# The transposition of the next group's row maxima, three steps later in the walk of a core turn

## What was changed

When the units of the second half of the next group, and three more, have been put in the list, `maxrows` of that half is inserted into what is left of the walk: before, in front of it in the turns that have a group after next, and otherwise behind two steps; now behind three steps in every turn. The list is built as it goes, so the units behind that point are placed anew.

```diff
             if units == min(NU - NU0 + RING, len(walk1)):
-                walk2.insert(0 if next2 else min(2, len(walk2)), ("maxrows", 1, 1))
+                walk2.insert(min(3, len(walk2)), ("maxrows", 1, 1))
             continue
```

## What the kernel has to compute

```python
def _local_causal_attention(q, k, v):
    ...
    scores = jnp.einsum('bhqd,bhkd->bhqk', qh, kh) * hd ** (-0.5)
    causal = jnp.tril(jnp.ones((S, S), dtype=bool))
    scores = jnp.where(causal, scores, jnp.float32(-1000000000.0))
    attn = jax.nn.softmax(scores, axis=-1)
    out = jnp.einsum('bhqk,bhkd->bhqd', attn, vh)
...
out = g * mem_out + (1.0 - g) * local_out
return out @ w_o.T
...
x = x + 0.5 * _L0_ffn_ref(_layernorm(x, axis=-1), ...)
x = x + _L0_attn_ref(_layernorm(x, axis=-1), ...)
x = x + 0.5 * _L0_ffn_ref(_layernorm(x, axis=-1), ...)
```

## Where the time went without the edit

| what | before |
|---|---|
| time, median of 3 runs | 1235.66 us (1235.07 to 1236.49) |
| the profiled execution's own time | 1237.17 us |
| its span | 1235.4 us |
| TensorE (PE) busy | 1210.9 us, 98% of the span |
| VectorE (DVE) busy | 818.0 us, 66% |
| ScalarE (ACT) busy | 612.6 us, 50% |
| GpSimd (POOL) busy | 404.6 us, 33% |
| shares of the chain that ended last | PE 83%, DVE 10%, issue 3%, ACT 2% |

### One profiled run, no edit

One profiled execution on the slowest core, in us unless ns is written; L12 is line 12 of the kernel. 1 busy time (PEld: TensorE's weight loads), 2 busy tenths in 40 slices (PEclk: granted clock), 3 DMA queues, 4 the chain that ended last, 5 costly groups with the idle time before them and its releaser, 6 DMA issues.

```text
span 1235.4 us, 22386 instructions
## 1 busy us (share of the span) xinstructions
PE 1210.9 (98%) x8011; PEld 851.6 (69%) x8016; DVE 818.0 (66%) x2273; ACT 612.6 (50%) x984; POOL 404.6 (33%) x627
## 2 busy tenths in 40 slices
PE   9999999999999999999999999999999999999999
PEld 7988888888888866444434444443436999888997
DVE  7665665666565488899999989999943444444441
ACT  6454352525162332677767767766776222333222
POOL 3243332424232424333233232333323223332223
PEclk9999999999999999999999999999999999999999
DMA  8020110202020374956655555564021111111100
GB/s 307 1 85 25 62 55 32 65 22 86 1 85 5 103 158 62 145 102 100 101 100 110 88 89 90 96 104 73 24 63 49 45 54 35 49 40 37 47 18 18
DMA packets 85942, 87.45 MB, mean 71 GB/s; under 512 B 16444, under 2 KB 68668, under 8 KB 85564
## 3 DMA queue, kind: packets, MB, share of 16 engines
q1 hardware_dynamic: 85832, 86.04, 32.0%
HBM read 51.75 MB, written 33.84 MB: 69 GB/s over the span
## 4 chain that ended last, share of the span: by engine, by line
PE 83%; DVE 10%; issue 3%; ACT 2%; POOL 1%; DMA 0%; POOLq 0%; SPq 0%; ACTq 0%; DVEq 0%
PE big L564 29%; PE bank L593 15%; PE bank L564 11%; PE bank L1903 9%; PE bank L1867 8%; PE big L1886 7%; DVE part_mx L1570 5%; DVE bank L1565 3%; PE bank L524 1%; ACT PT L1304 1%; DVE part_mx L1565 1%; PE bank L1911 1%; POOL gT_l L716 1%; PE bank L530 0%; DVE X L1486 0%
## 5 line engine op out<-in xcount | busy, mean ns | idle before, releaser
L1304 ACT ACTIVATE PT<-big 128x1024 f32<-128x1024 f32 (+3 forms) x384 | 293.3, 810 | 117.5 <-PE big L1886 116.1
L1570 DVE TENSOR_REDUCE part_mx<-bank 128x1 f32<-128x512 f32 (+2 forms) x460 | 291.0, 684 | 26.3 <-PE bank L1867 26.1
L629 ACT ACTIVATE silu<-big 128x512 f32<-128x512 f32 x127 | 76.1, 599 | 269.9 <-PE big L564 252.0
L1867 PE MATMUL bank<-K,Q 96*128 96x128 bf16 (+2 forms) x1280 | 204.0, 264 | 3.7 <-DVE part_mx L1565 1.2
L1086 POOL TENSOR_SCALAR_AFFINE_SELECT PT<-PT 128x256 f32<-128x256 f32 x256 | 103.8, 409 | 280.8 <-ACT PT L1304 276.1
L1867 PEld LDWEIGHTS bank<-K,Q 96*128 96x128 bf16 x1280 | 96.2, 97 | 144.2 <-DVE part_mx L1570 67.5
L1886 PE MATMUL big<-Q,K 99*128 99x512 bf16 (+3 forms) x768 | 187.8, 327 | 3.2 <-ACT PT L1304 3.1
L1903 PE MATMUL bank<-PT,Vg 128*32 128x512 f32 (+3 forms) x1536 | 164.1, 499 | 0.5 <-POOL PT L1086 0.2
L593 PE MATMUL bank<-wd_h,gT_h 128*128 128x256 f32 x512 | 147.2, 287 | 0.4 <-POOL gT_l L716 0.4
L593 PE MATMUL bank<-wd_h,gT_l 128*128 128x256 f32 x512 | 144.4, 282 | 0.0
L593 PE MATMUL bank<-wd_l,gT_h 128*128 128x256 f32 x512 | 144.2, 282 | 0.0
(11 more groups left out here) (248 smaller groups left out, 2201.7 us busy)
## 6 DMA issues: line engine op xcount, KB each, us to landing
Q<-q_parts SPq DMA_DIRECT2D x192, 64.0 KB, 4.6
K<-k_parts SPq DMA_DIRECT2D x96, 128.0 KB, 5.2
v_groups<-va SPq DMA_DIRECT2D x32, 256.0 KB, 2.5
Vg<-v_groups SPq DMA_DIRECT2D x16, 512.0 KB, 7.7
o_groups<-Osb SPq DMA_DIRECT2D x32, 256.0 KB, 2.6
o_in<-o_groups SPq DMA_DIRECT2D x128, 32.0 KB, 1.8
o_in<-o_sums SPq DMA_DIRECT2D x128, 32.0 KB, 1.8
X<-in_x SPq DMA_DIRECT2D x7, 512.0 KB, 9.7
```

What stands on the lines that cost most here:

```text
L629: act.activation(silu[:, j % 2, :], up_bank(f, c, j)[0], ACT.Silu).then_inc(f.silu_done.sem, 1)
L1304: act.activation(PT[:, h0:h0 + 2, 0:w], st[:, :, 0:w], ACT.Exp, scale=SCALE).then_inc(p_done.sem, 1)
L1570: dve.tensor_reduce(part_mx[:, g % 2, col:col + (nh - 1) * CT + 1:CT, slot], s, AX.X, ALU.max).then_inc(ring_free.sem, 1)
L1867: last = pe.matmul(s[:, j * nk * P:(j + 1) * nk * P], Q[g][0:PARTS, qt // CT, h0 + j, qt % CT * P:(qt % CT + 1) * P], K[g][0:PARTS, h0 + j ...
```

## Forecast, written ahead of the run

TensorE and VectorE were taken as both close to full in the sixteen core turns, tied through three score banks. About 0.5 us in 14 turns gives 7 us: 1235.7 less 7 is 1228.7 us, range 1223 to 1235.5.

## Timing with the edit

About level: a run takes 0.34% less time than it did.

| what | before | after |
|---|---|---|
| time, median of 11 runs each | 1236.49 us (1234.33 to 1237.18) | 1231.61 us (1229.48 to 1234.13) |
| ratio of the times | | 0.9966, 95% interval 0.9958 to 0.9974 |
| span of the profiled execution, its granted clock | 1235.4 us, 0.997 | 1228.4 us, 0.999 |
| TensorE busy | 1210.9 us | 1209.4 us |
| VectorE busy | 818.0 us | 817.6 us |

The kernel is faster by 4.2 us by the ratio and by 4.9 us by the medians. The two profiled spans differ by 7.0 us; single executions of the kernel after lie 4.7 us apart, so the runs decide and not this pair of spans. The granted clock is not the cause of the gain: executions in which it was 0.997 took 1236.4 to 1237.3 us before (the runs of that kernel beside the experiments) and 1231.6 to 1232.8 after, and at 0.999 they took 1234.6 to 1236.1 and 1230.2 to 1230.9.

A forecast was written before the change was run, and what follows sets the result against it.

The forecast's parts named there:

- TensorE's 0.53 us before the transposition: In the turn shown, TensorE idles 0.53 us for the first masked unit's bank; moving the transposition three steps later removes this.
- the fourth unit of the group after next would come about 0.5 us sooner: In the turn shown, the fourth unit comes about 0.5 us sooner, removing most of VectorE's 0.70 us gap.
- 14 turns would each gain about 0.5 us: Over the core turns, about 0.5 us in 14 turns gives 7 us; idle time before the transposition is 7.4 us.
- nothing is added: At the moved transposition: no new cost, as its row maxima serve the next group's second half, several steps off.
- The way to the other side: Behind the moved transposition a unit waits for a masked unit's bank: 0.6 us in 14 turns, 1244 us; chance slower 0.12.

## Looking back

### Why the prediction was right, and where it was too high

The main cause of the gain is the wait of TensorE for a score bank that VectorE was still masking. Before, the transposition of the row maxima stood right behind three units of the group after next and needed the bank of the first, a masked one: TensorE stood idle for 0.53 us in each of 14 turns, 7.4 us in all. (A unit is a block of 512 score columns that VectorE reduces to maxima, on the diagonal with a mask.) After the change that idle time is 0.0 us. The touched stretch of a turn, from VectorE's last reduction over the maxima of one half group to that over the next half's, fell from 8.51 to 8.16 us, which is 4.9 us over 14 turns, and the time fell from 1236.49 to 1231.61 us (ratio 0.9966, 0.9958 to 0.9974).

Point by point:

- That TensorE's 0.53 us before the transposition would go: right. With the transposition moved alone, and the units in the old order, the kernel took 1232.83 us against 1236.76 (ratio 0.9971); with the units in the new order and the transposition put back it took 1241.6 us, slower than before (ratio 1.0035). The move brought the gain.
- That the fourth unit of the group after next would come about 0.5 us sooner and close most of VectorE's gap of 0.70 us before it: that gap is gone, and the 0.5 was too low. The unit comes 0.79 us sooner, since not only the 0.53 us of waiting went from its way but the transposition's own 0.28 us too. But VectorE's gap was a consequence and not a second thing to win. With only the fourth unit put ahead, so that this gap closed while TensorE waited 0.61 us more, the kernel took 1247.33 us (ratio 1.0083), and VectorE ran dry later in the turn, for 0.65 and 0.43 us.
- That 14 turns would each gain about 0.5 us, 7 us in all: the direction was right and the size too high. The step that failed is "nothing is added". The list behind the moved transposition is built anew, the sixth unit falls behind a P.V step and a score pair, VectorE stands 0.36 us before it, and TensorE then waits 0.21 us at the third unit of the next turn. With the new order of the units and the transposition at its old place both new waits came as well (0.20 and 0.21 us), so they belong to that order. 0.53 less 0.21 is 0.32 us a turn, and 0.35 was measured, in place of the 0.5 of the sum.
- That 0.5 us a turn was there to be had is shown: with the transposition behind the P.V step and the units in the old order no wait of over 0.15 us came in its place, the stretch took 7.95 us and the kernel 1227.7 us against 1235.44 (ratio 0.9941, 7.3 us).
- The way to the other side, a unit that waits for a masked unit's bank with a P.V step behind it, exists: with the transposition moved alone TensorE waits 0.30 us in this way. There it took back part of the gain, not all; in the change as made this wait does not appear, since the sixth unit comes later.

In all six orders that were run the time followed TensorE's waits: the touched stretch less those of over 0.15 us took 7.95 to 8.07 us (7.86 to 8.08 with the shorter ones counted too), where the stretch itself took 7.95 to 9.21. Before the change the wait at the transposition held up a P.V step that needed nothing from it. Its exponentials and its own start, before:

```profile
652.36 1.94 ACT L1304 ACTIVATE PT<-big 128x1024 f32<-128x1024 f32 x2 [1.11 <-PE big L1886]
...
655.45 1.07 PE L1903 MATMUL bank<-PT,Vg 128*32 128x512 f32 x8
```

The Trainium skill says of this, in "PSUM — Partial Sum Buffer", section "Engine vs sequencer instructions", that a weight load can overlap matmuls in flight but that matmuls start and complete in program order. The trace agrees: the exponentials that this P.V step reads were done by 654.30 us (652.36 + 1.94), and it started at 655.45, behind the transposition at 655.13.

What stays open: one turn, which has no group after next, had its transposition moved by one step only; it showed no such wait before or after and was not tried by itself. Whether the new order of the units is worth something beside the moved transposition (0.9966 with it, 0.9971 without) can't be told by these ratios, whose intervals overlap. The traces say yes: in the 14 turns the stretch takes 8.15 to 8.22 us with it and 8.31 to 8.50 without, about 0.15 us a turn or 2.1 us in all. The few executions at the same granted clock of 0.999 agree, with 1230.2 and 1230.9 us against 1232.5 to 1233.4.

### What to carry to other kernels

When one step takes a buffer from a ring, look up whose buffer it is at that place, and put the step where the previous user is long done, with a piece of work in front of it that needs no ring buffer. Moving one entry of a list that a model builds moves the entries behind it too: compare the whole lists, since the new waits come from there. When two engines show waits on each other, both sums can fit a change equally well, as here before and after; change the order by hand so that one engine's gap closes while the other waits, and see which the time follows. Closing VectorE's gap by making TensorE wait lost 10.3 us here.

### What the runs showed that was not expected

A gap of VectorE, of an engine that is busy for 92% of the time (27.64 us from 660 to 690 us, before), moved rather than counted: with the fourth unit put ahead one gap of 0.70 us became two of 0.65 and 0.43 us, and with the transposition moved alone it came back as 0.39 us before the last unit. And idle time before a weight load is no wait of TensorE by itself. In the fastest order (the transposition behind the P.V step) the load of the transposition shows 0.84 us of it, put down to the masked reduction, while TensorE streams the P.V step, and the matmul shows no idle time:

```profile
652.98 0.09 PEld L1915 LDWEIGHTS bank<-ident,rmx 128*16 128x16 f32 x1 [0.84 <-DVE part_mx L1569]
652.98 0.28 PE L1915 MATMUL bank<-ident,rmx 128*16 128x128 f32 x1
```

In the kernel before, the same 0.84 us stands before the load of a score pair behind a P.V step of the same size, put down to ScalarE:

```profile
656.44 0.11 PEld L1886 LDWEIGHTS big<-Q,K 99*128 99x128 bf16 x2 [0.84 <-ACT PT L1304]
```

So this idle time goes with the P.V step ahead, and the releaser that is named beside it need not be what was waited for.
